# Second-layer attention: weighted sums in pairs of tiles, the band's chores one to two steps later

**Trace summary.** How to read it: one execution, slowest core, us unless ns; L and a number is a source line. 1 busy time by engine, 2 the same in 40 slices (tenths; PEclk the granted TensorE clock), 3 DMA queues, 4 the chain that set the end, 5 groups by cost and what they waited for, 6 DMA issues and landing times. The chain is left out here.

```text
span 1075.6 us, 19002 instructions; the slowest of 8 cores (1049.3 to 1075.6 us)
## 1 busy us (share of the span) xinstructions
PE 879.7 (82%) x7097; PEld 492.8 (46%) x7097; DVE 678.5 (63%) x1149; ACT 577.9 (54%) x1131; POOL 160.6 (15%) x342
## 2 busy tenths in 40 slices
PE   3599999998974579899999998997649338888858
PEld 2033333333442235555555555565427226666646
DVE  3778788871026274665777776852355638999954
ACT  2067777786323355676778776774324235444422
POOL 0100001000000300010000100110000017666610
PEclk9599999999996555897999998999869768999979
DMA  2214345410002585665787777640000041111100
GB/s 68 79 50 131 119 140 175 119 56 2 1 0 90 173 259 163 184 183 169 206 261 226 202 220 213 185 138 2 1 0 1 1 116 50 47 47 47 37 2 5
DMA packets 117371, 112.09 MB, mean 104 GB/s; under 512 B 20880, under 2 KB 104896, under 8 KB 117280
## 3 DMA queue, kind: packets, MB, share of 16 engines
q1 hardware_dynamic: 115216, 110.36, 35.0%
q10 hardware_dynamic: 2064, 0.52, 0.2%
HBM read 64.72 MB, written 45.91 MB: 103 GB/s over the span
## 5 line engine op out<-in xcount | busy, mean ns | idle before, releaser
L1345 DVE TENSOR_REDUCE l_att_negmax<-psum 128x1 f32<-128x1024 f32 x128 | 155.8, 1224 | 44.1 <-PE psum L1266 44.1
L1392 ACT ACTIVATE l_att_probsT<-psum 128x512 f32<-128x512 f32 x256 | 148.9, 597 | 45.7 <-PE psum L1285 43.9
L992 DVE TENSOR_REDUCE l_att_negmax<-psum 128x1 f32<-128x1024 f32 x128 | 156.7, 1224 | 4.4
L1036 ACT ACTIVATE l_att_probsT<-psum 128x512 f32<-128x512 f32 x156 | 94.4, 607 | 27.8 <-PE psum L883 23.5
L990 DVE TENSOR_TENSOR psum<-psum,l_att_bias 128x256 f32<-128x256 f32 (+1 forms) x128 | 52.8, 413 | 77.1 <-PE psum L862 53.2
L1285 PE MATMUL psum<-l_att_qb,l_att_kb 75*128 75x512 bf16 x256 | 97.5, 384 | 0.3
L1266 PE MATMUL psum<-l_att_ka,l_att_qa 72*128 72x512 bf16 x256 | 83.2, 409 | 15.1 <-DMA l_att_ka<-l_k_dram 13.0
L1299 PE MATMUL psum<-l_att_probsT,l_att_v 128*32 128x256 f32 x1024 | 81.6, 391 | 0.3 <-issue 0.2
L569 ACT ACTIVATE l_att_probs<-psum,l_att_negmax 128x1024 f32<-128x1024 f32 x32 | 35.7, 1115 | 75.1 <-DVE l_att_negmax L517 74.8
L878 PE MATMUL psum<-ident,l_att_windows 128*128 128x128 f32 x352 | 72.0, 296 | 3.3 <-DMA l_att_q<-l_att_max_rows 2.1
L1048 ACT ACTIVATE l_att_windows<-psum,l_att_negmax 128x256 f32<-128x256 f32 (+1 forms) x128 | 59.8, 468 | 18.7 <-DVE l_att_negmax L992 18.6
(11 more groups left out here) (377 smaller groups left out, 1584.9 us busy)
## 6 DMA issues: line engine op xcount, KB each, us to landing
l_bias_scratch<-l_att_bias_rows SPq DMA_DIRECT2D x16, 1024.0 KB, 7.1
l_att_bias<-l_bias_scratch SPq DMA_DIRECT2D x16, 1024.0 KB, 9.8
l_band_scratch<-l_att_windows SPq DMA_DIRECT2D x32, 512.0 KB, 5.4
l_att_band<-l_band_scratch SPq DMA_DIRECT2D x16, 1024.0 KB, 7.2
l_bias_scratch<-l_fill SPq DMA_DIRECT2D x8, 384.0 KB
l_band_scratch<-l_fill SPq DMA_DIRECT2D x8, 384.0 KB
l_att_qa<-l_q_dram SPq DMA_DIRECT2D x16, 144.0 KB
l_att_ka<-l_k_dram SPq DMA_DIRECT2D x16, 144.0 KB
```

The lines of the kernel that those rows point to most:

```text
L992: nc.vector.tensor_reduce(negmax[head % 2][:, u:u + 1], flat, AX.X, ALU.max, negate=True).then_inc(maxed, 1)
L1036: nc.scalar.activation(probsT[n % NP][:, half * CH:(half + 1) * CH], turned_bank[half], ACT.Exp).then_inc(probs_ready[half], 1)
L1345: nc.vector.tensor_reduce(negmax[j][:, u:u + 1], score_bank[s % 2].rearrange("p a n -> p (a n)"), AX.X, ALU.max, negate=True).then_inc(max ...
L1392: nc.scalar.activation(probsT[s % NP][:, h * CH:(h + 1) * CH], turned_bank[h], ACT.Exp).then_inc(probs_ready[h], 1)
```

**Old kernel.**

- median of 3 runs (1073.8 to 1084.24): 1077.01 us
- the profiled execution: 1077.68 us, its span 1075.6 us (core 2)
- spans of the 8 cores: 1049.3 to 1075.6 us
- busy over the span: TensorE, VectorE, ScalarE: 82%, 63%, 54%
- VectorE, per step: add of the bias (L990), row maximum (L992): 0.41 us, 1.22 us
- VectorE, per head: sum of the band's left part (L1005), twice; copy of the output (L999): 0.69 us each; 0.68 us
- ScalarE: one half of the exponentials (L1036), of the band's (L1054): 0.61 us, 0.64 us

**Reference program.**

```python
def _rel_idx(seq_len):
    r = jnp.arange(seq_len)
    dist = r[None, :] - r[:, None]
    return jnp.clip(dist, -MRP, MRP) + MRP          # MRP = 64
rk = embK[idx]
rv = embV[idx]
logits = jnp.einsum('bhqd,bhkd->bhqk', q, k) + jnp.einsum('bhqd,qkd->bhqk', q, rk)
w = jax.nn.softmax(logits, axis=-1)
out = jnp.einsum('bhqk,bhkd->bhqd', w, v) + jnp.einsum('bhqk,qkd->bhqd', w, rv)
```

**Change tried.** The weighted sums are issued at every second step, for two tiles at once, where before only the first two tiles of a head went together. ScalarE's exponentials of the band's left part go from steps UT + 4 and UT + 5 to UT + 6 and UT + 7, VectorE's sums of them from UT + 5 and + 6 to UT + 7 and + 8, with a third buffer for the sums. The band's turns go one step later, both products of the turned band to one step (LAG + 7), the turn of the output five steps later (LAG + 16), and the first bias chore of a head one step later.

```diff
--- before.py
+++ after.py
@@ -625,7 +625,7 @@
     FULL = STACK + NPART
     EDGE = BAND // 4
     FOUR = S // 4
-    KEPT, OUT = LAG + 10, LAG + 11
+    KEPT, OUT = LAG + 10, LAG + 16
     with ExitStack() as ctx:
         q = [c.sb(ctx, f"{tag}_q{j}", [FULL, S], BF16) for j in range(NQS)]
         k_first, k_last = [[c.sb(ctx, f"{tag}_{s}{j}", [FULL, S], BF16) for j in range(NKS)] for s in ("k_first", "k_last")]
@@ -637,7 +637,7 @@
         bias = [c.sb(ctx, f"{tag}_bias{j}", [P, UT, BAND], F32) for j in range(NB)]
         band = c.sb(ctx, f"{tag}_band", [P, UT, BAND], F32)
         bandT = [c.sb(ctx, f"{tag}_bandT{j}", [P, 4, P], F32) for j in range(2)]
-        left = [c.sb(ctx, f"{tag}_left{j}", [P, UT], F32) for j in range(2)]
+        left = [c.sb(ctx, f"{tag}_left{j}", [P, UT], F32) for j in range(3)]
         ident = c.sb(ctx, f"{tag}_ident", [P, P], BF16)
         negmax = [c.sb(ctx, f"{tag}_negmax{j}", [P, UT], F32) for j in range(2)]
         none = c.sb(ctx, f"{tag}_none", [P, UT], F32)
@@ -703,8 +703,8 @@
         use_of = {("bias", x // 4, x % 4): x for x in range(8)}
         step_chores = {}
         for n in STEPS:
-            for kind, x, offset in (("bias", 0, 7 - 3 * UT), ("bias", 1, 2 - 2 * UT), ("bias", 2, 3 - 2 * UT), ("bias", 3, 4 - 2 * UT),
-                                    ("max", 0, UT + 1), ("band", 0, UT + 5), ("band", 1, UT + 6), ("out", 0, OUT)):
+            for kind, x, offset in (("bias", 0, -2 * UT), ("bias", 1, 2 - 2 * UT), ("bias", 2, 3 - 2 * UT), ("bias", 3, 4 - 2 * UT),
+                                    ("max", 0, UT + 1), ("band", 0, UT + 6), ("band", 1, UT + 7), ("out", 0, OUT)):
                 head = head_at(n, offset)
                 if kind == "bias" and n < UT - 1:
                     head = 2 if x == n else None
@@ -811,7 +811,7 @@
 
             def finish(head):
                 over_u = recip[:, :].rearrange("p (u z) -> p u z", z=1).broadcast_to([P, UT, DH])
-                lefts = left[head % 2][:, :].rearrange("p (u z) -> p u z", z=1).broadcast_to([P, UT, DH])
+                lefts = left[head % 3][:, :].rearrange("p (u z) -> p u z", z=1).broadcast_to([P, UT, DH])
                 pool.wait_ge(left_made, 2 * (head + 1))
                 after(pool, head_done, head)
                 nc.gpsimd.tensor_tensor(whole[:, :, :], lefts, rel["embv"][:, 0:1, 0:DH].broadcast_to([P, UT, DH]), ALU.mult)\
@@ -885,7 +885,7 @@
 
             def weighted(n, head, t):
 
-                if t == 0:
+                if t % 2 == 0:
                     return
                 if t == 1:
                     pe.wait_ge(v_ready, head + 1)
@@ -895,7 +895,7 @@
                 for half in range(2):
                     pe.wait_ge(probs_ready[half], n + 1)
                 pieces = []
-                for tile in ((0, 1) if t == 1 else (t,)):
+                for tile in (t - 1, t):
                     for m, u0, u1 in ((2, 0, tile + 1), (1, tile + 1, tile + 2), (0, tile + 2, UT)):
                         for quad in range(4):
                             q0, q1 = max(u0 * P, quad * FOUR), min(u1 * P, (quad + 1) * FOUR)
@@ -907,7 +907,7 @@
                     last = nc.tensor.matmul(out_bank[quad * QUAD:(quad + 1) * QUAD, at:at + q1 - q0], v[head % 2][:, m, tile, :],
                                             probsT[(n - t + tile) % NP][:, q0:q1], start=(t == 1 and quad not in quads[:y]),
                                             stop=(t == UT - 1 and quad not in quads[y + 1:]))
-                last.then_inc(pv_done, 2 if t == 1 else 1)
+                last.then_inc(pv_done, 2)
 
             def rel_out(head, half):
 
@@ -972,7 +972,7 @@
                 if (at := tile_at(n, LAG + 2)):
                     weighted(*at)
                 for half in range(2):
-                    if (head := head_at(n, LAG + 6 + half)) is not None:
+                    if (head := head_at(n, LAG + 7)) is not None:
                         rel_out(head, half)
                 if n in step_chores:
                     chore(*step_chores[n])
@@ -1000,9 +1000,9 @@
 
             def sum_left(head, half):
                 dve.wait_ge(left_lit, 2 * head + half + 1)
-                after(dve, head_done, head - 1)
+                after(dve, head_done, head - 2)
                 us = slice(4 * half, 4 * half + 4)
-                nc.vector.tensor_reduce(left[head % 2][:, us], band[:, us, 0:P], AX.X, ALU.add).then_inc(left_made, 1)
+                nc.vector.tensor_reduce(left[head % 3][:, us], band[:, us, 0:P], AX.X, ALU.add).then_inc(left_made, 1)
 
             def sum_parts(head):
                 dve.wait_ge(side_made, used("out", head))
@@ -1023,7 +1023,7 @@
                     sum_parts(head)
                     invert(head)
                 for half in range(2):
-                    if (head := head_at(n, UT + 5 + half)) is not None:
+                    if (head := head_at(n, UT + 7 + half)) is not None:
                         sum_left(head, half)
                 if (at := tile_at(n, 0)):
                     top(*at)
@@ -1081,7 +1081,7 @@
                 if (at := tile_at(n, LAG)):
                     exps(1, *at)
                 for half in range(2):
-                    if (head := head_at(n, UT + 4 + half)) is not None:
+                    if (head := head_at(n, UT + 6 + half)) is not None:
                         light_left(head, half)
 
 
```

**Effect.** Faster: a run takes 2.5% less time than it did.

| | before | after |
|---|---|---|
| median | 1075.4 us (4 runs, 1073.45 to 1084.24) | 1044.96 us (4 runs, 1041.53 to 1092.05) |
| ratio to the kernel before, 95% interval | | 0.9748, 0.9702 to 0.9794 |
| the profiled execution, its spans by core | 1077.68 us, 1049.3 to 1075.6 us | 1041.71 us, 1026.6 to 1039.6 us |

A forecast was written before the change was run, and what follows sets the result against it. The prediction took TensorE to bound the second layer's attention, with losses in waits passing through other engines. Its terms, 12.7 + 5 + 3 - 5 = 16 us, gave 1061 us, range 1046 to 1075.

The forecast's parts named there:

- TensorE's waits behind ScalarE: Second layer's attention: TensorE waits 12.7 us behind ScalarE's exponentials of the late band; nearly all comes back.
- The turns move one step: Band's turns go one step later, exponentials two; two steps, about 2.6 us each, exceed the longest wait of 4.5 us.
- way to a slower time: VectorE's crowding delays scores about 1 us per head, clock drops, old wait moves to turns: about 1090 us; slower 0.07.
- Low clock: Stretches of second layer's attention where idle time lowers TensorE's clock, some 3 us each, two or three: 5 us credited.
- Pairs: Weighted sums two tiles at once: at most 0.2 us for each of 48 new pairs, 3 us credited for overlap.
- VectorE's three loaded steps: Output totals, output copy beside a band sum, other sum: middle step 3.0 against 2.6 us; 0.3 us per head, 5 us charged.

**Why the prediction was right in direction and low in size.**

The prediction had the kernel 16 us faster; it became some 27 us faster (ratio 0.9748, 0.9702 to 0.9794). The main cause is that every reader of the transfers that come late, the exponentials on ScalarE and the turns and the first bias chore on TensorE, went one to two steps later together, so that no engine stands at them and TensorE keeps its clock. With these moves alone, without pairs and without the joined products, the kernel was at 0.9835 of the kernel before (0.979 to 0.9879), about two thirds of the gain. Between the first and the last copy of the output bank (L999, one per head), mean of the 8 cores, the time fell from 297.3 to 282.0 us with the moves alone, TensorE's idle time in it from 9.5 to 1.6 us and the time at half clock in it from 12.4 to 1.7 us: 7.9 us of idle time and half of 10.7 us (an estimate: at half the clock, half of the time is lost) make 13.2 of the 15.3 us. The period of a head fell from 20.2 to 19.4 us.

The sum was 12.7 us for TensorE's waits behind ScalarE, 5 us for the clock, 3 us for the pairs, less 5 us for VectorE. For the moves it thus had 12.7 us in all, and they gave 1.65%, some 18 us (13 to 23); for pairs and joined products it had 3 us, and they gave the other 0.9%, some 9 us. Step by step:

- **TensorE loses 12.7 us behind ScalarE, which stands 31.1 us at the band's exponentials; nearly all of it comes back.** Right that ScalarE's wait had to go: with only the exponentials put back into the changed kernel the time rose to 1095.97 us, 1.9% above the kernel before. Wrong where the prediction put it all down to the reader on ScalarE: with only the exponentials later in the kernel before, the ratio was 0.999, and TensorE was idle 9.7 us on the mean core, as before (9.5). The transfer lands no earlier for it: in that run TensorE waited 4.9 us for the band itself, at its turns, and 5.3 us for the queries, on the slowest core; on the slowest core before it had waited for the band not at all and for the queries 2.8 us. The 12.7 us were also the slowest core's own. The mean core had 7.5 us of this wait, and core 0, with 4.9 us, still came to the end of its last head 23 us sooner.
- **The turns move one step, so the wait does not come back there.** The prediction's way to a slower time, with a small chance, was that the old wait moves to the turns. With pairs, joined products and later exponentials, but turns and chores where they were, just that happened: 7.8 us of TensorE's waits for the band and 6.6 us for the queries on one core, ratio 0.996. In the full change it did not happen (0.1 and 1.4 us on the mean core), so moving the turns was right. The first bias chore, which waits for the queries, has no place in the prediction's account.
- **Low clock, 5 us.** The direction was right, but the amount depends on the core. The slowest core before had 31 us at half clock and has 7 us after, which is worth some 12 us (an estimate: half of the difference); the mean core had 11 and has 4 us, worth some 3.5 us. The prediction read its price from counts of matmuls in windows of 24 us, which also depend on where in a head a window starts. All three falls on the slowest core before, between its first and thirteenth head, stand at waits of TensorE: two within waits of 3.22 and 2.41 us behind the copy of the bias rows, and the third right behind the wait below, with the granted clock at half from 481.3 us on for 17 us:

```profile
...
480.44 0.38 PE L938 MATMUL psum<-l_embk_stack,l_att_q 72*128 72x256 bf16 x2 [1.68 <-DMA l_att_q<-l_q_dram]
...
```

  This one fell while TensorE was already busy again, so its price stands behind the wait. The Trainium skill, page "TensorE: Matmul & The Clock Gate", section "Loop structure matters more than you think", says that a long wait for a DMA between the matmuls lets TensorE go cold, to its lower clock. The trace agrees in direction, with 53 us at half clock on the mean core where the exponentials were put back, and 2 us where only the moves were made; the waits here are much shorter than the page's example.
- **Pairs, 3 us.** Somewhat low. With the waits away, three pairs a head shorten the period by 0.24 us without and 0.38 us with the joined products, 0.08 to 0.13 us each, 4 to 6 us over 16 heads. With the waits in place they gave nothing (1.005). The prediction took at most 0.2 us a pair from the durations, 2 x 0.65 against 1.10 us, but these overlap; from its start to the next product a single sum took 0.57 us and a pair 1.03 us, which makes 0.11 us. The Trainium skill, "TensorEngine Tiling (Array Packing)", section "Key Properties", says that a change of tiling mode drains the array. A weighted sum is of 128 x 32 tiles between products of other shapes, so a pair is one such change fewer each way; no run isolated the drain itself.
- **The two products of the turned band: left out of the sum.** This is the term that was missing. Each half writes two of the four 32-partition quarters of the output bank. Apart, 8 passes took 0.56 us each time; joined, 16 passes took 0.59 us. Joining them shortened the period by 0.57 us a head in the changed kernel (19.18 to 18.61) and by 0.43 us where the tiles were single (19.42 to 18.99), 7 to 9 us over 16 heads, the largest saving of busy time in the change. The same page and section say that different tiles work independently, and the trace agrees. In the kernel's time, putting them apart again cost only 0.3% (0.9781 against 0.9748, intervals overlap), since at 18.6 us a head other waits appear: TensorE was idle 4.9 us on the mean core, against 1.0 us with the products apart.
- **VectorE's three loaded steps, 5 us against.** VectorE now has extra work in three steps in a row: the totals of the output, then the copy of the output bank with one sum of the band, then the other sum. The prediction charged 5 us for it, and no such loss came. The loaded steps do stand together, 7.2 us of work without a pause (507.44 to 514.60 us on one core), but TensorE's next scores waited for the windows behind them 0.2 us at most on any core, and VectorE waited for TensorE again directly after. A step of a head is 18.6 / 8 = 2.3 us; VectorE's work in it is (8 x 1.63 + 2 x 0.68 + 0.68 + 0.7) / 8 = 2.0 us, so it has room to catch up.

Moves alone give 1.65% and the whole change 2.5%; the remaining 0.9% goes to pairs and joined products together. How it splits between the two in the kernel's time is open: undone one at a time they cost 1.3% and 0.3%, with intervals that overlap. The traces put the joined products first, by the periods above. Also open is which of the moved chores counts most, as they share one bank and one slot per step and were moved as a set. Why the changed kernel with the exponentials put back has so much more low clock than the kernel before is seen only in its longer idle time (21.8 against 9.5 us of TensorE on the mean core), and was not tested further. The same holds for the kernel before with the two products joined and nothing else, which had 35 us of low clock and 16.6 us of idle time.

**What to carry to other kernels.**

In a software pipeline whose engines run in order, a late transfer must be answered at all its readers: moving one only hands the wait to the next, and a part that gives nothing alone (0.999 here) can be what the whole gain hangs on (1.019 when only it was put back). So before pricing a saved microsecond, ask whether the stretch that it lies in ends at a transfer with a fixed landing time; if so, the saving is waited for, as the joined products were: alone in the kernel before they took about 8 us of work off TensorE and added 7.1 us of idle time. Put products that write different quarters of the output partitions directly behind each other, and judge a schedule by how evenly its periods repeat.

**What was not expected of the hardware.**

- A head's period without waits repeats to 0.01 us (19.42 us three times running), so one profile tells differences of 0.1 us a head that the kernel's time, with intervals of half a per cent, does not.
- Two groups of eight 128 x 32 passes on different quarters take 0.59 us together and 0.56 us each when apart.
- An idle stand of TensorE of only 1.68 us was followed by 17 us at the half clock, which began after the stand had ended. Not every such stand is: on core 2 of the changed kernel one of 1.87 us, ended at 653.86 us, had no half clock behind it for the next 50 us and more. With the exponentials put back, TensorE was idle 21.8 instead of 9.5 us on the mean core, and had 53 instead of 11 us at the low clock.
